# An LSTM kernel with attention and experts beside it: the experts' second layer earlier in each block of steps, and two element-wise jobs moved on GpSimd

## The chip, the core and the metric

The kernel runs on one core of a Trainium2 chip. A core has five engines with instruction queues of their own: TensorE (PE in the profile; its weight loads are the rows named PEld), VectorE (DVE), ScalarE (ACT), GpSimd (POOL) and SyncE (SP, which only issues DMAs here). They run side by side and wait for one another through semaphores. SBUF is the on-chip memory that all of them use; PSUM is where TensorE writes its products, in banks of 512 fp32 columns by 128 partitions.

The metric is the time of one execution on the device in microseconds. The kernel before was run three times: 562.15, 564.23 and 564.39 us, median 564.23 us.

## The reference

Four layers are applied one after another to `x`, which has 4 sequences of 256 steps and 128 features, each with a residual:

```python
x = x + attention(x, cond)   # 16 heads of 64; each token attends to the conditioning vector and to tokens t-1, t, t+1
x = x + rnn(x)               # h = tanh(x_t @ Wx + b + h @ Wh), 256 steps
x = x + lstm(x)              # a = x_t @ Wx + b + h @ Wh; i, f, o = sigmoid, g = tanh; c = f*c + i*g; h = o*tanh(c)
x = x + experts(x)           # 4 experts and a shared one: gelu(x @ w1 + b1) @ w2 + b2, hidden width 512;
                             # the weights of the best two of the 4 experts come from means over the sequence
```

All is fp32. The two recurrences are serial: each step of the LSTM needs the hidden state of the step before.

## The kernel before, in words

Features lie on the 128 partitions, tokens on the columns. The sequence is cut into 8 chunks of 32 steps, that is of 128 columns (32 steps by 4 sequences). The program is a pipeline of **iterations** `i` of 32 **slots** `s`; one slot is one LSTM step. In iteration `i` the LSTM works on chunk `i`, the simple recurrence is 22 steps ahead, the attention prepares chunk `i + 2`, and the experts work on chunk `i - 1`, which the LSTM has finished. Iterations -2 and -1 fill the pipeline, 0 has no experts yet, 1 and 5 are written out, 2 to 4 are a hardware loop, 6 and 7 have no attention any more, and 8 does the experts of the last chunk alone.

In every slot each engine runs the LSTM step first, and then what the tables of slots give it. The function `iteration` of each engine has that order; nothing is reordered at run time.

- **The LSTM step** (functions `lstm`, L566 to L578 on TensorE): 8 matmuls of 4 columns with `h_hi` (L573) and 4 with `h_lo` (L577), which together carry the hidden state in two fp16 parts; ScalarE turns the gates into `cell` (L756); VectorE makes `cell_prod` (L1077) and the new `cell` (L1080), both from SBUF alone; ScalarE makes the tanh (L769, into PSUM); VectorE makes `h_hi` (L1084), `h_full` (L1086) and `h_lo` (L1089). The start of `h_hi` is used below as the mark of a step. TensorE's slot `s` begins with the matmuls that need the `h_hi` of slot `s - 1`; what it does after them in slot `s` stands before the matmuls of slot `s + 1`, and can so delay the `h_hi` of slot `s + 1`.
- **The recurrence** (L590, L592 on TensorE, L744 and L745 on ScalarE, `r_lo` at L840 on GpSimd): three more matmuls of 4 columns in a slot, up to slot 9 of iteration 7.
- **The attention of a chunk**, in 8 blocks of 128 channels: keys and queries in slots 0 to 7 (L481, L488; they use `k_bank` and `q_bank`), their products on GpSimd in slots 4 to 11 (`prod`, L800, 128x384), scores on TensorE in slots 8 to 13 (L503), softmax from slot 16, weights spread on TensorE in slots 22 to 29 (L535, into `q_bank` and `h_bank` in turn), multiplied with the values on VectorE (`term`, L1046), added up on GpSimd (`pair` and `att`, L815 and L818, function `add_terms`), and projected on TensorE in slots 24 to 31 (L541).
- **The inputs of the two recurrences**: for the simple one, in slots 10 and 26 (L548, L550, before the recurrence's own matmuls); for the LSTM, `x1` = `x0` + `r_full` (function `residual1`, L1060 on VectorE, in slots 10 and 26), and then five matmuls from `x1`, one with the biases (L555) and four with the gates' weights (L557), in slots 11 to 14 and 28 to 31.
- **The experts of a chunk** (20 units in each layer: 5 experts by 4 blocks of the hidden width; a unit is one fp32 matmul of 128 columns, two rows of the profile). The table `BESIDE_LSTM` (L137) gives how many units each slot takes: the first layer (L604, with the gelu at L727 on ScalarE) two in each of slots 0 to 9, the second (L616) two in each of slots 16 to 19 and one in each of slots 20 to 31. All experts of the second layer add up in `y_bank`; ScalarE takes an expert's sum away (L737) before the next may begin, which is the wait on `y_ready` in `expert_out`.

GpSimd's order in a slot is `r_lo`, then a wait for this slot's `cell` where it has a product or terms to do, then those. In slot `22 + cb` it waits for `cell` and then for the `term` that VectorE makes after the LSTM step of the same slot.

Of the kernel before, what the change touches and what calls it, by code (L numbers as in the profile page):

```python
# [41 lines left out]
B = 4  # L42
# [81 lines left out]
class Experts:  # L124
# [7 lines left out]
    def units(self, s):  # L132
# [4 lines left out]
BESIDE_LSTM = Experts([(layer, n) for layer in (W1, W2) for n in range(NET)],  # L137
                      [2] * 10 + [0] * 6 + [2] * 4 + [1] * 12)
ALONE = Experts([(W1, 0), (W1, 1), (W2, 0), (W1, 2), (W2, 1), (W1, 3), (W2, 2), (W1, 4), (W2, 3), (W2, 4)], [4] * 10)
# [25 lines left out]
def program(nc, xT, cond_vecs, rows, wq, wk, wv, wo, w_rx, w_rh, w_lx, w_lh, gate_w, time_w, fw1, fw2,  # L165
            biases, bias_of, scales, identity, ones_head, spread, lower, out):
    with ExitStack() as ctx:
# [127 lines left out]
        def y_ps(c, n):  # L295

            if isinstance(c, int) and c == NCHUNK - 1:
                return (k_bank, q_bank)[n % 2][:, 0:CHUNK]
            return y_bank[:, 0:CHUNK]

# [27 lines left out]
        def cols(buf, start, n):  # L328
            return buf[:, bass.ds(start, n)]
# [101 lines left out]
        def _(pe):  # L431
# [91 lines left out]
            def spread_weights(c, cb):  # L523

                if cb == 0:
                    pe.wait_ge(alpha_rows_ready, c + 1)
                    pe.wait_ge(q_ready, CB * c + CB)
                else:
                    need(pe, term_ready, CB * c + cb - 1)
                    if cb == 1 and not (isinstance(c, int) and c < NCHUNK and c <= 2):  # L530
                        pe.wait_ge(gel_ready, NET * HB * (c - 2))
                    if isinstance(c, int) and c == 0 and cb == 1:
                        pe.wait_ge(av_out_ready, 1)
# [73 lines left out]
            def expert_out(c, n, hb):  # L607
                if hb == 0:
                    if isinstance(c, int) and c == NCHUNK - 1:
                        pe.wait_ge(y_ready, NET * c + max(n - 1, 0))  # L610
                    elif n == 0:
                        pe.wait_ge(gel_ready, NET * HB * (c + 1))
                    else:
                        pe.wait_ge(y_ready, NET * c + n)
                pe.wait_ge(gel_ready, NET * HB * c + HB * n + hb + 1)
# [178 lines left out]
        def _(pool):  # L794
# [17 lines left out]
            def add_terms(c, cb):  # L812
# [5 lines left out]
                pool.tensor_tensor(att[:, cb % NATT, :], pair[:], term[:, cb % 2, 2, :], ALU.add).then_inc(att_ready, 1)  # L818

            def keep_x2(c, half):  # L820

# [10 lines left out]
            def iteration(i, do_lstm, do_rec, do_attn, do_experts):  # L832
                experts = experts_of(i)
                key_slot, prod_slot, score_slot, softmax_slot, spread_slot, apply_slot, out_slot = attention_slots(i)
                for s in range(STEPS):
                    r = rec_step(i, s) if do_rec else None
                    if r is not None:
                        pool.wait_ge(r_full_ready, r + 1)
                        ring = ring_of(r, s)
                        pool.tensor_tensor(r_lo[:], r_full[:, ring, :], r_hi[:], ALU.subtract).then_inc(r_lo_ready, 1)  # L840
                    if do_attn:
                        if do_lstm and (0 <= s - prod_slot < CB or 0 <= s - apply_slot < CB):
                            pool.wait_ge(cell_ready, STEPS * i + s + 1)
                        if 0 <= s - prod_slot < CB:
                            products(i + 2, s - prod_slot)
                        if s == softmax_slot + 3:
                            base(i + 2)
                        if 0 <= s - apply_slot < CB:
                            add_terms(i + 2, s - apply_slot)
                    if do_experts:  # L850
# [8 lines left out]
        def _(dve):  # L859
# [194 lines left out]

            def residual1(k, half):

                dve.wait_ge(r_full_ready, HALF * k + HALF)
                need(dve, xwl_done, k - 1)
                need(dve, x2_ready, k - 1)
                dve.tensor_tensor(x1[:, half * HALF:(half + 1) * HALF, :],  # L1060
                                  cols(x0, HTOK * k, HTOK).rearrange("p (t b) -> p t b", b=B),
                                  r_full[:, half * HALF:(half + 1) * HALF, :], ALU.add).then_inc(x1_ready, 1)

            def residual2(i, half):
# [109 lines left out]
            def iteration(i, do_lstm, do_rec, do_attn, do_experts):  # L1174
# [5 lines left out]
                for s in range(STEPS):  # L1180
                    if do_lstm:
                        lstm(i, s)
                        if s in X2_SLOTS:
                            residual2(i, X2_SLOTS[s])
                    if do_rec:
                        k = block_of(i, X1_SLOTS, s)
                        if k is not None:
                            residual1(k, k_half(k, X1_SLOTS, s))
                    if do_attn:
# [94 lines left out]
```

## Time and profile before

| | |
|---|---|
| runs | 562.15, 564.23, 564.39 us |
| the profiled execution, its own time | 562.49 us |
| its span, first to last instruction | 560.7 us |
| mean granted TensorE clock over the span | 0.612 of 2.4 GHz |
| TensorE busy (matmul, weight load) | 86%, 73% |
| VectorE, ScalarE, GpSimd busy | 58%, 40%, 32% |

The span leaves out 1.8 us around the first and last instruction. A share of busy time is a mean over stages with different limits, so it does not tell what ends a step; the timeline of single steps does. The granted clock is at one of two levels, 0.5 (1.2 GHz) and 1.0 (2.4 GHz), and changes between them several times in an iteration's course. The rows that matter are shown further below.

### The profile page before, as it was taken

Reading aid. Unit: us, or ns where it says so; the run is one execution under the profiler, and the core shown is the slowest. Engines: PE = TensorE matmul, PEld = TensorE weight load, DVE = VectorE, ACT = ScalarE, POOL = GpSimd, SP = SyncE. Lnnn points to the kernel's source line nnn. Section 1 sums busy time; section 2 is a strip of 40 time slices with the busy share of each in tenths; the row PEclk is TensorE's granted clock in tenths of the full one; section 3 lists DMA queues with packets and bytes.
Section 4 is the critical chain, followed back from the end, with each engine's and each line's share of the span. In section 5 each row is a group of like instructions: output and inputs, shape, how many; then the busy total and the mean of one; then the engine's idle time right before and its main releaser. Section 6 shows DMA issues by size and latency. Waiting matters only on the chain.

```text
span 560.7 us, 16534 instructions
## 1 busy us (share of the span) xinstructions
PE 479.6 (86%) x5723; PEld 411.3 (73%) x5723; DVE 323.7 (58%) x1749; ACT 225.7 (40%) x1319; POOL 180.3 (32%) x483
## 2 busy tenths in 40 slices
PE   5738699869989999999989999998999988978692
PEld 5437388558867997798779977897789766866582
DVE  2966136567656665676567555767565444444427
ACT  1302214322834364336433554355434533542342
POOL 0506664325342534152515261426143111100000
PEclk9858555555965577557855595569555555555558
DMA  7710000000000000000000000000000000000001
GB/s 231 205 38 1 1 1 2 2 2 2 2 3 1 2 4 2 3 2 1 0 0 0 0 0 0 0 2 3 1 2 3 1 3 1 1 4 1 0 1 38
DMA packets 8136, 7.90 MB, mean 14 GB/s; under 512 B 1831, under 2 KB 6572, under 8 KB 8076
## 3 DMA queue, kind: packets, MB, share of 16 engines
q1 hardware_dynamic: 8076, 7.13, 4.4%
q8 instruction: 34, 0.56, 0.4%
q14 instruction: 26, 0.21, 0.1%
HBM read 6.61 MB, written 0.52 MB: 13 GB/s over the span
## 4 chain that ended last, share of the span: by engine, by line
PE 60%; DVE 19%; ACT 10%; issue 6%; POOL 3%; DMA 1%; ACTq 0%; SPq 0%; DVEq 0%; POOLq 0%
PE gates_bank L573 11%; PE y_bank L616 9%; PE gates_bank L577 6%; PE h_bank L604 5%; PE k_bank L541 4%; DVE cell L1080 4%; ACT cell_bank L769 3%; PE k_bank L481 3%; DVE cell_prod L1077 3%; DVE h_hi L1084 3%; PE y_bank L604 3%; ACT cell L756 3%; PE gates_bank L557 3%; PE k_bank L503 3%; PE q_bank L488 2%
## 5 line engine op out<-in xcount | busy, mean ns | idle before, releaser
L573 PEld LDWEIGHTS gates_bank<-h_hi,wl_parts 128*128 128x128 f16 x2040 | 81.7, 106 | 75.1 <-DVE h_hi L1084 70.5
L573 PE MATMUL gates_bank<-h_hi,wl_parts 128*128 128x4 f16 x2040 | 95.3, 169 | 36.0 <-DVE h_hi L1084 34.8
L840 POOL TENSOR_TENSOR r_lo<-r_full,r_hi 128x4 f16<-128x4 f32 x256 | 51.6, 202 | 215.4 <-ACT r_full L745 213.3
L1077 DVE SCALAR_TENSOR_TENSOR cell_prod<-cell 128x8 f32<-128x8 f32 x256 | 45.1, 176 | 100.2 <-ACT cell L756 96.3
L756 ACT ACTIVATE cell<-gates_bank 128x16 f32<-128x16 f32 x256 | 47.3, 185 | 132.8 <-PE gates_bank L577 125.1
L616 PE MATMUL y_bank<-gel,fw_s 128*128 128x128 f32 x280 | 92.8, 456 | 0.9 <-ACT y_all L737 0.7
L769 ACT ACTIVATE cell_bank<-cell 128x4 f32<-128x4 f32 x256 | 45.4, 177 | 88.5 <-DVE cell L1080 88.5
L1084 DVE SCALAR_TENSOR_TENSOR h_hi<-cell,cell_bank 128x4 f16<-128x4 f32 x256 | 40.4, 158 | 63.5 <-ACT cell_bank L769 63.5
L800 POOL TENSOR_TENSOR prod<-q_s,kd_s 128x384 f32<-128x384 f32 x64 | 64.0, 1001 | 28.4 <-ACT q_s L697 14.7
L616 PEld LDWEIGHTS y_bank<-gel,fw_s 128*128 128x128 f32 x280 | 70.6, 324 | 2.2 <-ACT y_all L737 1.4
L577 PE MATMUL gates_bank<-h_lo,wl_parts 128*128 128x4 f16 x1020 | 66.3, 169 | 0.0
L1080 DVE SCALAR_TENSOR_TENSOR cell<-cell_prod 128x4 f32<-128x4 f32 x256 | 52.6, 206 | 8.7
L744 ACT ACTIVATE r_hi<-rec_bank 128x4 f16<-128x4 f32 x256 | 44.7, 175 | 26.2 <-PE rec_bank L592 23.1
L590 PE MATMUL rec_bank<-r_hi,wr_parts 128*128 128x4 f16 x510 | 50.0, 168 | 1.8 <-ACT r_full L745 1.6
L541 PE MATMUL k_bank<-att,wo_s 128*128 128x128 f32 x128 | 46.1, 461 | 1.3 <-POOL att L818 1.3
L604 PE MATMUL h_bank<-x,fw_s 128*128 128x128 f32 x160 | 45.4, 376 | 1.6 <-DVE x L1070 0.9
L1089 DVE TENSOR_TENSOR h_lo<-cell_bank,h_hi 128x4 f16<-128x4 f32 x256 | 41.5, 162 | 8.9
L577 PEld LDWEIGHTS gates_bank<-h_lo,wl_parts 128*128 128x128 f16 x1020 | 46.2, 105 | 0.1
L592 PE MATMUL rec_bank<-r_lo,wr_parts 128*128 128x4 f16 x255 | 42.5, 167 | 1.3 <-POOL r_lo L840 0.7
L745 ACT ACTIVATE r_full<-rec_bank 128x4 f32<-128x4 f32 x256 | 43.4, 169 | 0.0
L815 POOL TENSOR_TENSOR pair<-term 128x128 f32<-128x128 f32 x64 | 29.2, 456 | 41.5 <-DVE term L1046 31.7
L590 PEld LDWEIGHTS rec_bank<-r_hi,wr_parts 128*128 128x128 f16 x510 | 37.0, 109 | 5.3 <-ACT r_full L745 2.6
(199 smaller groups left out, 881.0 us busy)
## 6 DMA issues: line engine op xcount, KB each, us to landing
fw_s<-in_fw SPq DMA_DIRECT2D x10, 256.0 KB
x_in<-in_xT SPq DMA_DIRECT2D x1, 512.0 KB, 3.6
wk_s<-in_wk SPq DMA_DIRECT2D x1, 512.0 KB, 4.3
wv_s<-in_wv SPq DMA_DIRECT2D x1, 512.0 KB, 5.8
wq_s<-in_wq SPq DMA_DIRECT2D x1, 512.0 KB, 5.8
wo_s<-in_wo SPq DMA_DIRECT2D x1, 512.0 KB, 6.6
out_y<-acc SPq DMA_DIRECT2D x1, 448.0 KB, 3.2
spread_f<-in_spread SPq DMA_DIRECT2D x6, 64.0 KB, 4.3
```

Of the source, the lines that this page charges most:

```text
L541: pe.matmul(proj_ps, wo_s[:, cb, :], att[:, cb % NATT, :], start=(cb == 0), stop=(cb == CB - 1)).then_inc(proj_done, 1)
L573: pe.matmul(gates_ps[half][:, gate, col, :], wl_parts[:, part, gate * P:(gate + 1) * P], h_hi[:], start=False, stop=False, skip_group_chec ...
L577: last = pe.matmul(gates_ps[half][:, gate, col, :], wl_parts[:, 0, gate * P:(gate + 1) * P], h_lo[:], start=False, stop=True, skip_group_c ...
L590: pe.matmul(dst, wr_parts[:, part, :], r_hi[:], start=False, stop=False, skip_group_check=True)
L604: pe.matmul(hid_ps[hb % 2], fw1_s[:, n, hb * P:(hb + 1) * P], x2[:, :, :], start=True, stop=True).then_inc(hid_done, 1)
L616: pe.matmul(y_ps(c, n), fw2_s[:, n, hb, :], gel[:, n % NHID, hb, :], start=(hb == 0), stop=(hb == HB - 1)).then_inc(y_done, 1)
L756: act.activation(cell[:, 0:4, :], gates_ps[s // HALF][:, :, s % HALF, :], ACT.Tanh, scale=lstm_back).then_inc(gates_ready, 1)
L769: act.activation(cell_tanh, cell[:, 4, :], ACT.Tanh, scale=0.5).then_inc(cell_tanh_ready, 1)
L800: pool.tensor_tensor(prod[:, cb % NPROD, :, :], repeat_mid(q_s[:, cb, :], 3), window(kd_s[:, cb, :]), ALU.mult).then_inc(prod_ready, 1)
L1077: dve.scalar_tensor_tensor(cell_prod[:], cell[:, 0:2, :], 1.0, cell[:, 3:5, :], ALU.add, ALU.mult).then_inc(cell_prod_ready, 1)
L1080: dve.scalar_tensor_tensor(cell[:, 4, :], cell_prod[:, 1, :], 0.5, cell_prod[:, 0, :], ALU.mult, ALU.add).then_inc(cell_ready, 1)
L1084: dve.scalar_tensor_tensor(h_hi[:], cell[:, 2, :], 1.0, cell_tanh, ALU.add, ALU.mult).then_inc(h_hi_ready, 1)
```

## The change

Three things are done.

1. The second layer of the experts moves: two units in each of slots 10 and 11, three in each of slots 12 to 16, one in slot 17, and none after. So that an expert need not wait for ScalarE to take the one before it away, odd experts add up in `q_bank`, which the queries of slots 0 to 7 have left and the spread weights of slot 22 need again. The waits are changed to fit: an expert waits for the one two before it; the first odd expert waits for the queries of the chunk to be read; the first spread matmul waits for the last odd expert to be read.
2. `residual1`, which forms `x1`, goes from VectorE to GpSimd, in the same slots 10 and 26. Beside the LSTM it waits for the slot's `cell` first. It stands after `r_lo` and before the slot's product or terms.
3. Beside the LSTM, GpSimd adds the terms one slot later (slots 23 to 30 in place of 22 to 29), after that slot's `cell`.

```diff
 BESIDE_LSTM = Experts([(layer, n) for layer in (W1, W2) for n in range(NET)],
-                      [2] * 10 + [0] * 6 + [2] * 4 + [1] * 12)
+                      [2] * 10 + [2, 2] + [3] * 5 + [1] + [0] * 14)
...
-            return y_bank[:, 0:CHUNK]
+            return (y_bank, q_bank)[n % 2][:, 0:CHUNK]
...
                     pe.wait_ge(q_ready, CB * c + CB)
+                    if not (isinstance(c, int) and c <= 2):
+                        pe.wait_ge(y_ready, NET * (c - 2) - 1)
...
-                        pe.wait_ge(y_ready, NET * c + n)
+                        need(pe, y_ready, NET * c + n - 1)
+                        if n == 1 and not (isinstance(c, int) and c + 3 >= NCHUNK):
+                            pe.wait_ge(q_ready, CB * (c + 3) + CB)
...
+            def residual1(k, half):
+
+                pool.wait_ge(r_full_ready, HALF * k + HALF)
+                need(pool, xwl_done, k - 1)
+                need(pool, x2_ready, k - 1)
+                pool.tensor_tensor(x1[:, half * HALF:(half + 1) * HALF, :],
+                                  cols(x0, HTOK * k, HTOK).rearrange("p (t b) -> p t b", b=B),
+                                  r_full[:, half * HALF:(half + 1) * HALF, :], ALU.add).then_inc(x1_ready, 1)
...
+                    sum_slot = apply_slot + 1 if do_lstm else apply_slot
+                    k = block_of(i, X1_SLOTS, s) if do_rec else None
+                    if do_lstm and (k is not None or do_attn and (0 <= s - prod_slot < CB or 0 <= s - sum_slot < CB)):
+                        pool.wait_ge(cell_ready, STEPS * i + s + 1)
+                    if k is not None:
+                        residual1(k, k_half(k, X1_SLOTS, s))
                     if do_attn:
-                        if do_lstm and (0 <= s - prod_slot < CB or 0 <= s - apply_slot < CB):
-                            pool.wait_ge(cell_ready, STEPS * i + s + 1)
...
-                        if 0 <= s - apply_slot < CB:
-                            add_terms(i + 2, s - apply_slot)
+                        if 0 <= s - sum_slot < CB:
+                            add_terms(i + 2, s - sum_slot)
```

The function `residual1` and its call are taken out of VectorE's part.

What TensorE does in slot 12 of the loop, before the change. `prod` holds the attention's products, `x,wlx_s` is an input matmul of the LSTM:

```order
L573 MATMUL gates_bank<-h_hi,wl_parts 128x4 x8
L577 MATMUL gates_bank<-h_lo,wl_parts 128x4 x4
L588 REGISTER_ALU
L590 MATMUL rec_bank<-r_hi,wr_parts 128x4 x2
L592 MATMUL rec_bank<-r_lo,wr_parts 128x4
L503 MATMUL k_bank<-prod,ones_head_s 16x128 x3
L557 MATMUL gates_bank<-x,wlx_s 128x64
```

The same slot in the changed kernel (its lines are two to four higher). `gel,fw_s` is a unit of the experts' second layer:

```order
L575 MATMUL gates_bank<-h_hi,wl_parts 128x4 x8
L579 MATMUL gates_bank<-h_lo,wl_parts 128x4 x4
L590 REGISTER_ALU
L592 MATMUL rec_bank<-r_hi,wr_parts 128x4 x2
L594 MATMUL rec_bank<-r_lo,wr_parts 128x4
L503 MATMUL k_bank<-prod,ones_head_s 16x128 x3
L620 MATMUL q_bank<-gel,fw_s 128x128 x3
L559 MATMUL gates_bank<-x,wlx_s 128x64
```

Three units now stand between the scores and the LSTM's input, and ahead of the next step's `h_hi` matmuls; in slots 22 to 31 the unit that stood behind `att,wo_s` is gone.

What GpSimd does in slots 9 to 11 of an iteration that is written out, in the changed kernel (before, the row of `x` is not there):

```order
L804 TENSOR_TENSOR prod<-q_s,kd_s 128x384
L853 TENSOR_TENSOR r_lo<-r_full,r_hi 128x4
L829 TENSOR_TENSOR x<-x,r_full 128x64
L804 TENSOR_TENSOR prod<-q_s,kd_s 128x384
L853 TENSOR_TENSOR r_lo<-r_full,r_hi 128x4
L804 TENSOR_TENSOR prod<-q_s,kd_s 128x384
```

The addition that forms `x1` stands ahead of slot 10's product, and both stand ahead of slot 11's `r_lo`.

## Rows read from the trace of the kernel before

**Rows 1.** The page: the span, and the granted clock in 40 slices, in tenths.

```profile
span 560.7 us, 16534 instructions
...
PEclk9858555555965577557855595569555555555558
```

**Rows 2.** Stretches: length, busy us (count) of PE, PEld, DVE, ACT, POOL, PEclk, DMA.

```profile
258.70:275.80 17.10, 15.67 (x254) 13.54 (x254) 10.97 (x65) 11.44 (x65) 9.24 (x18) 1.00 0.00 0
...
293.80:310.90 17.10, 16.70 (x201) 15.79 (x201) 12.11 (x56) 5.44 (x38) 8.94 (x26) 0.50 0.00 0
312.80:320.20 7.40, 7.40 (x73) 7.21 (x72) 3.89 (x23) 4.61 (x21) 0.76 (x4) 0.50 0.00 0
```

**Rows 3.** The same view, slots 10 to 17 of iterations 6 and 7 (eight steps each).

```profile
445.50:458.70 13.20, 9.99 (x141) 8.58 (x141) 6.24 (x42) 4.45 (x33) 1.81 (x9) 0.50 0.01 2
498.20:511.10 12.90, 9.49 (x117) 8.00 (x117) 5.98 (x41) 3.37 (x17) 0.00 (x0) 0.50 0.01 3
```

**Rows 4.** Timeline of VectorE, slots 22 and 31 of iteration 0, then of iteration 3.

```profile
121.93 0.16 DVE L1084 SCALAR_TENSOR_TENSOR h_hi<-cell,cell_bank 128x4 f16<-128x4 f32 x1 [0.24 <-ACT cell_bank L769]
...
137.99 0.16 DVE L1084 SCALAR_TENSOR_TENSOR h_hi<-cell,cell_bank 128x4 f16<-128x4 f32 x1 [0.24 <-ACT cell_bank L769]
...
293.77 0.16 DVE L1084 SCALAR_TENSOR_TENSOR h_hi<-cell,cell_bank 128x4 f16<-128x4 f32 x1 [0.24 <-ACT cell_bank L769]
...
310.87 0.16 DVE L1084 SCALAR_TENSOR_TENSOR h_hi<-cell,cell_bank 128x4 f16<-128x4 f32 x1 [0.24 <-ACT cell_bank L769]
```

**Rows 5.** Timeline of TensorE's weight loads at 1.2 GHz, iteration 3, slots 12, 27 and 29.

```profile
276.26 0.14 PEld L503 LDWEIGHTS k_bank<-prod,ones_head_s 128*16 128x16 f32 x6
276.81 0.50 PEld L557 LDWEIGHTS gates_bank<-x,wlx_s 128*128 128x128 f32 x2 [0.41 <-issue]
...
301.30 0.52 PEld L573 LDWEIGHTS gates_bank<-h_hi,wl_parts 128*128 128x128 f16 x8
...
301.94 0.24 PEld L535 LDWEIGHTS h_bank<-alpha_rows,spread_s 96*128 96x128 f16 x3
302.13 0.55 PEld L541 LDWEIGHTS k_bank<-att,wo_s 128*128 128x128 f32 x2
302.56 0.55 PEld L616 LDWEIGHTS y_bank<-gel,fw_s 128*128 128x128 f32 x2
...
307.07 0.55 PEld L557 LDWEIGHTS gates_bank<-x,wlx_s 128*128 128x128 f32 x2
307.47 0.18 PEld L573 LDWEIGHTS gates_bank<-h_hi,wl_parts 128*128 128x128 f16 x1
```

**Rows 6.** The same view at 2.4 GHz, iteration 4, slot 7.

```profile
323.30 0.30 PEld L604 LDWEIGHTS h_bank<-x,fw_s 128*128 128x128 f32 x2
323.53 0.30 PEld L604 LDWEIGHTS y_bank<-x,fw_s 128*128 128x128 f32 x2
```

**Rows 7.** Timeline of VectorE and GpSimd: slot 22 of iteration 0, slots 10, 11 and 24 of iteration 3.

```profile
122.97 0.45 POOL L815 TENSOR_TENSOR pair<-term 128x128 f32<-128x128 f32 x1 [1.29 <-issue]
123.14 0.30 DVE L1080 SCALAR_TENSOR_TENSOR cell<-cell_prod 128x4 f32<-128x4 f32 x1
...
273.89 1.00 POOL L800 TENSOR_TENSOR prod<-q_s,kd_s 128x384 f32<-128x384 f32 x1
274.22 0.75 DVE L1060 TENSOR_TENSOR x<-x,r_full 128x64 f32<-128x64 f32 x1 [0.18 <-issue]
...
274.89 0.17 DVE L1077 SCALAR_TENSOR_TENSOR cell_prod<-cell 128x8 f32<-128x8 f32 x1
...
275.10 0.16 DVE L1080 SCALAR_TENSOR_TENSOR cell<-cell_prod 128x4 f32<-128x4 f32 x1
...
275.56 0.99 POOL L800 TENSOR_TENSOR prod<-q_s,kd_s 128x384 f32<-128x384 f32 x1 [0.51 <-DVE cell L1080]
...
299.59 0.30 POOL L824 COPY x_all<-x 128x64 f32 x1
```

**Rows 8.** Timeline of TensorE, slot 18 of iteration 3: the second expert's first unit.

```profile
286.38 1.23 PE L616 MATMUL y_bank<-gel,fw_s 128*128 128x128 f32 x4 [0.16 <-ACT y_all L737]
```

More of the change, by code:

```diff
@@ L1053, in residual0 @@
                                          ALU.add).then_inc(x0_ready, 1)
[L1055 to L1062, printed above, removed]
             def residual2(i, half):
@@ L1184, in iteration @@
                             residual2(i, X2_SLOTS[s])
[L1185 to L1188, printed above, removed]
                     if do_attn:
```

## The prediction, made before the changed kernel was run

> **What bounds the kernel now.** I read the page first: 560.7 us of span, TensorE's clock at full speed in few slices and at half in the rest [rows 1]. Then the timeline of single steps, since the LSTM is serial. Where nothing else is in the way a step takes 1.64 us: eight steps of iteration 6 fill 13.20 us with TensorE busy for 9.99 of it, and eight of iteration 7 fill 12.90 us (1.61 each) [rows 3]. That floor is the round from `h_hi` over the gates, two tanhs and three VectorE operations; this change does not touch it. Eight chunks of 32 steps at 1.64 us would be 420 us; what steps take above the floor is what can be won or lost.
>
> There is such an excess in slots 22 to 31. The nine steps from slot 22 to slot 31 take 17.10 us in iteration 3 (293.77 to 310.87), and TensorE is busy for 16.70 us of that stretch, at 1.2 GHz [rows 2, 4]. In iteration 0, which has the same attention but no experts, they take 16.06 us (121.93 to 137.99) [rows 4].
>
> Then the clock. In iteration 3 it is at 2.4 GHz over 258.70 to 275.80, that is from slot 2 to slot 11, where the slots get thin, and at 1.2 GHz in slots 22 to 31 [rows 2]. In iteration 4 it is still at 1.2 GHz over the first 7.40 us, with TensorE busy throughout [rows 2]. All through slots 10 to 17 of iterations 6 and 7 it is at 1.2 GHz [rows 3], as in all slices there [rows 1].
>
> **The prices.** At 1.2 GHz TensorE's own matmuls of a step (LSTM and recurrence) take 0.64 us of its queue (301.30 to 301.94), an fp32 unit of 128 columns 0.43 (302.13 to 302.56), a gate of the LSTM's input 0.40 (307.07 to 307.47), a block of scores 0.55 (276.26 to 276.81) [rows 5]. At 2.4 GHz a unit takes 0.23 [rows 6]. A slot costs what TensorE needs in it, where that is over the floor.
>
> **Part by part.**
>
> *Units leave slots 22 to 31* (iterations 1 to 5). Without them the nine steps become those of iteration 0: 16.06 in place of 17.10 [rows 4], about 1.0 us each, **-5.1**. Bounds: 0, if the stretch is bound by something else, and 19 us, if all nine steps fell to 1.64 (2.3 us each, and the collisions below gone in iteration 0 too, far off, since the attention stays).
>
> *Terms behind the cell.* Now `pair` starts just before the next step's `cell`, which then takes 0.30 us in place of 0.16; beside a product, `x1` took 0.75 [rows 7]. So a VectorE operation with both inputs in SBUF stands until GpSimd's operation is over. Started behind `cell`, `pair` and `att` (0.45 each and a gap) end about when the next `cell_prod` begins. In iterations 0, 1 and 5 I take four steps by 0.12 less slack elsewhere, 0.4 each: **-1.2**. In the loop, where registers hold the counts of the waits, GpSimd's job starts 0.30 us after `cell` has ended (275.26, then the product at 275.56 [rows 7]), so `att` still touches `cell_prod`: 0. Slot 26, where `x1` now goes ahead of `pair`: **+0.2** in all. Bounds: -3 and +1.
>
> *`x1` on GpSimd, slot 10.* By its neighbours (the copy of the same 128x64 took 0.30, `pair` with twice the columns 0.45 [rows 7]) it takes 0.30 us. The product of 1.00 us behind it starts later by that; it ended at 274.89, exactly when `cell_prod` could begin [rows 7], although `x1` waited too. So `cell_prod` is later by 0.35 in iterations 0, 1 and 5, and by 0.45 in the loop with its address work: **+2.4**. What VectorE saves is inside the same wait. Behind the product stand slot 11's `r_lo` and, on TensorE, slot 12's recurrence; both have 0.6 us to spare. Bounds: 0, if GpSimd slips it in, and 4.5 (0.75 six times).
>
> *Units in slots 10 to 17, iterations 1 to 5.* If the clock stays up, slot 12 holds 0.64 + three units at 0.23 + scores and a gate at half their price (0.28 and 0.20) = 1.81 us at most, 1.73 with some overlap; slots 12 and 13 are over the floor by about 0.12, the others not: **+1.2** over five iterations. Slot 18's wait for ScalarE of 0.16 us [rows 8] goes, three times: **-0.5**. That the clock stays up is my choice: the clock now falls after slots with no unit at all, and these slots get as much fp32 work as slots 4 to 9, in which it stayed up.
>
> *The same in iterations 6 and 7*, which run at 1.2 GHz [rows 3]. Now two units fit: 0.64 + 0.86 = 1.50. Three do not: slots 15 and 16 take 0.64 + 1.29 = 1.93, slots 12 to 14 with a gate 2.33, slot 11 with two units, a gate and the biases 2.03, slot 10 with the recurrence's input some 1.94. Above 1.64 that is 0.58 + 2.07 + 0.39 + 0.30 = 3.3 us in iteration 6. In iteration 7, with no recurrence (0.1 less) and a floor of 1.61, 2.6 us. Nothing is won back: slots 18 to 31 there were at the floor already. Together **+6.0**. Bounds: 0, if the clock rises there, and 6.5.
>
> *Prologue.* In iteration -1 one `x1` of 0.30 us stands on GpSimd between terms that are its limit: **+0.3**. The extra waits on TensorE (`q_ready`, `y_ready`) cost nothing: the queries are read by slot 8, the odd experts four slots before slot 22. ScalarE's 128-column read of an expert falls in the gap before the next gates, as it does now. The last iteration is unchanged.
>
> **The sum:** -5.1 - 1.2 + 0.2 + 2.4 + 1.2 - 0.5 + 6.0 + 0.3 = +3.3 us. The profiled execution took 562.49, so 565.8; the median of the runs is 564.23, so 567.5. The moment at which the clock rises differs from run to run, and so I take a value between: **566.5 us**. About 0.5% (2.8 us) is what a measurement of this kernel can tell from no change.
>
> **The rivals.**
>
> *The clock falls where it does now* (chance 0.1). The stretch at 2.4 GHz ends at 275.80 although TensorE had been busy for 15.67 of its 17.10 us [rows 2], so being busy is not enough, and in the loop slot 10 gets longer. From slot 12 on, each slot is then over the floor: twice 0.64 + 0.55 + 1.29 + 0.40 - 1.65 = 1.23, then 0.68, 0.8 and 0.28, 4.2 us in an iteration, 21 in five, less the 1.2 above: 565.8 + 19.8 = 586 us. If it falls in some iterations only, something between.
>
> *The clock rises in iterations 6 and 7* (0.2), at the price of faster units: three units at 0.23 fit the floor, 5 us of the 6.0 are not paid, and 566.5 becomes 561.5; with a cheaper `x1` 560. For it speaks that TensorE would be busy nearly all the time in slots 10 to 16. Against it: in 293.80 to 310.90 it was busy for 16.70 of 17.10 us and stayed at 1.2 GHz [rows 2]. In the Trainium skill, "TensorE: Matmul & The Clock Gate", section "What's actually happening", the throttled state is the default and activity releases it; by that rule the denser slots would be released and the time would be the 561.5 of this rival. The row of the busy stretch that stayed at 1.2 GHz disagrees, so I give it this chance and no more.
>
> *GpSimd hides `x1`* (0.15): it is formed in GpSimd's idle time before the product without moving it, the 2.4 us are not paid, 564 us, no change.
>
> My forecast has 0.55, half of it on either side of +0.5%. **The range** is 560 to 577: it takes in the second and third rivals, the bounds of `x1` and of the collisions, and a clock that falls early in two iterations, and leaves out most of the first rival. Chances: faster by over 0.5% 0.20, within 0.5% 0.41, slower by over 0.5% 0.39.
>
> **What would show it.** Right: slots 10 to 17 of iterations 1 to 5 at a granted clock of 1.00; slots 22 to 31 at about 16.0 us for nine steps; slots 12 to 14 of iteration 6 at 2.3 us a step and a clock of 0.50; slot 10's step at 2.0 to 2.4 us with `cell_prod` held by the product. Wrong: a clock that falls in slot 11 or 12 (first rival), one that rises in iteration 6 or 7 (second), or nine steps from slot 22 that stay at 17.

## The result, and the profile after

The changed kernel took 557.48 us (median of four runs, 556.83 to 559.24), the kernel before 564.1 us on the same chip. The ratio is 0.9894, 95% interval 0.9867 to 0.9921: faster by 1.1%. The profiled execution took 557.26 us, 5.2 less than the 562.49 of the one before. The prediction was 566.5 us with a range from 560 to 577; its sum was +3.3 us where the traces show -5.2. The medians below leave out one run of table_back (569.01 us) and one of late_fill2 (554.77 us), which fell into a slower state.

The page of the changed kernel, to be held against [rows 1]: span, and granted clock in tenths.

```profile
span 555.5 us, 16534 instructions
...
PEclk9857555555896589657975896579755565556557
```

The mean granted clock over the span is 0.669 where it was 0.612. One stretch at 2.4 GHz and slots 22 to 30 of the same iteration, then slots 10 to 17 of iterations 6 and 7 (columns: length, busy us and count of PE, PEld, DVE, ACT, POOL, granted clock, DMA):

```profile
256.20:283.50 27.30, 24.78 (x398) 21.57 (x398) 15.78 (x97) 16.45 (x93) 11.61 (x25) 1.00 0.00 0
289.77:305.34 15.57, 13.74 (x184) 12.22 (x184) 10.93 (x55) 4.56 (x36) 9.74 (x28) 0.50 0.00 0
436.44:451.90 15.46, 13.70 (x168) 13.03 (x167) 6.00 (x41) 6.00 (x37) 2.06 (x10) 0.61 0.01 2
...
491.45:506.28 14.83, 12.90 (x143) 12.10 (x142) 5.80 (x41) 4.96 (x21) 0.15 (x1) 0.62 0.01 2
```

In iteration 3 the clock is at 2.4 GHz for 27.30 us, up to slot 18, where it was 17.10 us up to slot 11 [rows 2]. The nine steps from slot 22 to slot 31 take 15.57 us in place of 17.10 [rows 2], less even than the 16.06 that iteration 0 took without experts [rows 4]. Slots 10 to 17 of iterations 6 and 7 take 15.46 and 14.83 us in place of 13.20 and 12.90 [rows 3]; the clock there was up only for 3.4 us, from slot 15 to slot 17.

Then two places on GpSimd and VectorE. Slots 10 and 11 of iteration 3, `x1` on GpSimd (L829), the product behind it, and the next step's `cell_prod` and `cell`:

```profile
269.94 0.32 POOL L829 TENSOR_TENSOR x<-x,r_full 128x64 f32<-128x64 f32 x1 [0.18 <-issue]
270.22 1.00 POOL L804 TENSOR_TENSOR prod<-q_s,kd_s 128x384 f32<-128x384 f32 x1
...
270.72 0.52 DVE L1085 SCALAR_TENSOR_TENSOR cell_prod<-cell 128x8 f32<-128x8 f32 x1 [0.70 <-ACT cell L760]
271.27 0.16 DVE L1088 SCALAR_TENSOR_TENSOR cell<-cell_prod 128x4 f32<-128x4 f32 x1
```

`cell_prod` starts at 270.72, takes 0.52 us in place of 0.17, and ends at 271.24, just after the product's end at 271.22. So VectorE stood until GpSimd's operation was over, as the prediction read from the trace before.

That is the port that the Trainium skill tells of ("SBUF — State Buffer", section "SBUF: two separate sides"): VectorE and GpSimd share a pair of ports as an exclusive lock, held for a whole instruction, which VectorE needs for two SBUF inputs when GpSimd reads SBUF. The rows agree: 0.52 us in place of 0.17, ended 0.02 us after the product.

Slot 23, with `pair` and `att` one slot later than before; the first row is the `cell` that GpSimd waits for, the last the next step's `cell_prod`:

```profile
290.99 0.20 DVE L1088 SCALAR_TENSOR_TENSOR cell<-cell_prod 128x4 f32<-128x4 f32 x1
...
291.27 0.45 POOL L819 TENSOR_TENSOR pair<-term 128x128 f32<-128x128 f32 x1
291.87 0.46 POOL L822 TENSOR_TENSOR att<-pair,term 128x128 f32<-128x128 f32 x1
...
292.44 0.17 DVE L1085 SCALAR_TENSOR_TENSOR cell_prod<-cell 128x8 f32<-128x8 f32 x1
```

`pair` starts 0.08 us after `cell` has ended at 291.19, and `att` ends at 292.33, 0.11 us before `cell_prod` begins. In the loop too the two no longer meet, in all these slots but one. In slot 26 `x1` stands ahead of `pair`, and the next step's `cell` takes 0.37 us:

```profile
296.86 0.32 POOL L829 TENSOR_TENSOR x<-x,r_full 128x64 f32<-128x64 f32 x1
297.14 0.46 POOL L819 TENSOR_TENSOR pair<-term 128x128 f32<-128x128 f32 x1
297.74 0.46 POOL L822 TENSOR_TENSOR att<-pair,term 128x128 f32<-128x128 f32 x1
...
297.85 0.37 DVE L1088 SCALAR_TENSOR_TENSOR cell<-cell_prod 128x4 f32<-128x4 f32 x1
```

### The profile page after: what moved, and what is told of

Same layout as the page of the kernel before. It is cut to its first block, busy times and chain, and to the rows that moved or that the text cites. A ratio compares the mean times of both kernels' runs of the same rounds, so it can differ in the third digit from the quotient of the medians.

```text
span 555.5 us, 16534 instructions
## 1 busy us (share of the span) xinstructions
PE 439.2 (79%) x5723; PEld 381.5 (69%) x5723; DVE 311.4 (56%) x1733; ACT 225.2 (41%) x1319; POOL 187.8 (34%) x499
## 4 chain that ended last, share of the span: by engine, by line
PE 51%; DVE 23%; ACT 11%; issue 8%; POOL 6%; DMA 1%; POOLq 0%; SPq 0%; DVEq 0%; ACTq 0%
PE gates_bank L575 9%; PE gates_bank L579 5%; DVE cell L1088 5%; PE h_bank L606 5%; DVE cell_prod L1085 4%; ACT cell_bank L773 4%; ACT cell L760 4%; DVE h_hi L1092 4%; PE q_bank L620 3%; PE k_bank L543 3%; PE k_bank L481 3%; PE y_bank L606 3%; PE y_bank L620 3%; PE k_bank L503 3%; PE gates_bank L559 2%
## 5 line engine op out<-in xcount | busy, mean ns | idle before, releaser
L1088 DVE SCALAR_TENSOR_TENSOR cell<-cell_prod 128x4 f32<-128x4 f32 x256 | 47.5, 186 | 8.7
L1094 DVE SCALAR_TENSOR_TENSOR cell_bank<-cell,cell_bank 128x4 f32<-128x4 f32 x256 | 40.8, 159 | 0.0
L606 PE MATMUL y_bank<-x,fw_s 128*128 128x128 f32 x160 | 39.8, 340 | 0.0
L543 PEld LDWEIGHTS k_bank<-att,wo_s 128*128 128x128 f32 x128 | 32.1, 309 | 8.8 <-POOL att L822 8.3
```

The lines of the kernel that those rows point to most:

```text
L543: pe.matmul(proj_ps, wo_s[:, cb, :], att[:, cb % NATT, :], start=(cb == 0), stop=(cb == CB - 1)).then_inc(proj_done, 1)
L606: pe.matmul(hid_ps[hb % 2], fw1_s[:, n, hb * P:(hb + 1) * P], x2[:, :, :], start=True, stop=True).then_inc(hid_done, 1)
L1088: dve.scalar_tensor_tensor(cell[:, 4, :], cell_prod[:, 1, :], 0.5, cell_prod[:, 0, :], ALU.mult, ALU.add).then_inc(cell_ready, 1)
```

## The experiments

Parts of the change were undone one at a time, then the clock, the second bank and the load of TensorE were tried by themselves. Ratios are to the kernel before on the same chip. Runs of one kernel spread over 1.5 us (table_alone, 558.35 to 559.88) to 6.8 us (late_fill2, 545.0 to 551.84), and the traces show one thing that moves by itself: the clock rises at another moment in each execution. In iteration 1 that is anywhere between 142.4 us, in late_fill3, and 151.5 us, in x1_vector. It moves in the prologue too: the first `h_hi` starts between 83.8 and 84.5 us in nine of the fifteen traces and between 85.8 and 86.1 us in the other six, where the last rise before 30 us comes at 25.1 us or later (in the nine at 24.1 or earlier); both groups have kernels with `x1` on either engine. So single steps of the traces are read beside the medians.

**table_alone**: both GpSimd parts undone; only the table and the second bank differ from the kernel before.

```diff
-                    sum_slot = apply_slot + 1 if do_lstm else apply_slot
+                    sum_slot = apply_slot
...
-                    if k is not None:
-                        residual1(k, k_half(k, X1_SLOTS, s))
```

(and `residual1` on VectorE, as before the change)

> The changed kernel (557.5 us) with both GpSimd parts undone, so that only the second layer's table and its second bank differ from the kernel before (564.2 us). Theory: the parts are not independent. What slots 22 to 31 hold at the end of a step is TensorE's queue as long as the units are there, and only without them do GpSimd's adds count. Then the nine steps from slot 22 take 15.8 us in the loop (15.57 + 0.37 of the terms undone - 0.16 of x1 undone) and 16.1 in iterations 1 and 5, that is 1.0 to 1.3 less than before, slot 31 gives another 0.2 to 0.3, and the time is 557.5 + 3.1 - 2.5 = 558 us. Rival, the prediction's terms for this part alone: -5.1 + 1.2 - 0.5 + 6.0, 565.8 us. Second rival: x1 on VectorE costs what the medians say (nothing), 560 to 561 us.

558.76 us, ratio 0.9916 (0.9892 to 0.9941). Slots 22 to 31 of iteration 3:

```profile
291.83:307.79 15.96, 13.99 (x184) 12.39 (x184) 11.45 (x55) 4.64 (x36) 8.94 (x27) 0.50 0.00 0
```

The table alone takes 1.0 to 1.1 us off the nine steps of each iteration from 1 to 5, 5.5 in all, and a further 0.8 between slot 31 and the next slot 0. By the ratios (0.9916 against 0.9894) it is most of the gain.

**table_back**: the old table, all in one bank, with both GpSimd parts kept.

```diff
-                      [2] * 10 + [2, 2] + [3] * 5 + [1] + [0] * 14)
+                      [2] * 10 + [0] * 6 + [2] * 4 + [1] * 12)
...
-            return (y_bank, q_bank)[n % 2][:, 0:CHUNK]
+            return y_bank[:, 0:CHUNK]
```

> The changed kernel (557.5 us) with one part undone: the experts' second layer stands in slots 16 to 31 again, all in the one bank; x1 on GpSimd and the later terms stay. Theory, from the steps of the two traces: slots 22 to 31 longer by 1.0 us in iterations 1 to 5 (+5), slots 31 to 0 by 0.16 (+0.8), the clock at 1.2 GHz from slot 11 on, which makes the plain steps up to slot 18 0.04 longer (+1.2), iterations 6 and 7 at the floor again (-4.3): about 560 us, slots 10 to 17 of iteration 6 at 13.3 us. Rival, the prediction's terms: +5.1 - 1.2 + 0.5 - 6.0 = -1.6, 556 us. Where the two GpSimd parts alone make the gain, 557.5 us or less.

561.71 us, ratio 0.9958 (0.9935 to 0.9981). The same stretch of iteration 3:

```profile
296.58:313.47 16.89, 16.64 (x201) 15.61 (x201) 10.75 (x54) 5.27 (x38) 9.62 (x27) 0.50 0.00 0
```

With the units in the slots the GpSimd parts move the nine steps from 17.10 only to 16.89: TensorE is busy for 16.64 of it, and it is the limit. Without the units (table_alone against the changed kernel) they take 15.96 to 15.57. In slot 31 the kernel with the old table also takes 0.07 to 0.27 us longer than the kernel before, 0.7 in five iterations, so that its steps outside the prologue, slots 0 to 9 and the tail add up to -0.3 us; in the changed kernel the same parts take off 2.1 (slots 10 and 22 to 30, against table_alone). By the steps the parts are worth more together than one by one. The medians do not show this: the two ratios, 0.9916 and 0.9958, multiply to 0.9874, and the changed kernel is at 0.9894 (0.9867 to 0.9921).

**terms_same_slot**: the terms again in slots 22 to 29.

```diff
-                    sum_slot = apply_slot + 1 if do_lstm else apply_slot
+                    sum_slot = apply_slot
```

> The changed kernel (557.5 us) with one part undone: GpSimd adds the terms in the slot of their product again (22 to 29). Theory: pair and att then run beside the next step's cell and cell_prod in the loop too, 0.1 to 0.2 us in each of five or six steps; slots 22 to 31 longer by 0.4 to 0.7 us in each of iterations 0 to 5, together +2.5 to +4: 560 to 561.5 us. Rival, the prediction's term: 0.4 in iterations 0, 1 and 5 and nothing in the loop, 558.7 us. Second rival: the units were all that mattered in slots 22 to 31; 557.5 us.

560.01 us, ratio 0.9914 (0.9885 to 0.9942). Slot 22 of iteration 3, VectorE and GpSimd:

```profile
295.74 0.17 DVE L1085 SCALAR_TENSOR_TENSOR cell_prod<-cell 128x8 f32<-128x8 f32 x1
295.94 0.32 DVE L1088 SCALAR_TENSOR_TENSOR cell<-cell_prod 128x4 f32<-128x4 f32 x1
...
295.79 0.45 POOL L819 TENSOR_TENSOR pair<-term 128x128 f32<-128x128 f32 x1 [1.24 <-issue]
```

`cell` waits for `pair` (0.32 us in place of the 0.20 above) and this step takes 1.77 us in place of 1.66. Over iterations 0 to 5 the nine steps are 3.1 us longer, 0.35 to 0.38 of it in each pass of the loop, for which the prediction had nothing.

**x1_vector**, and **late_x1** (late_even, below, with the same edit): `residual1` on VectorE again.

> The changed kernel (557.5 us) with one part undone: x1 is formed on VectorE again, in slots 10 and 26. Theory: on GpSimd x1 moves slot 10's product by some 0.35 us, but on VectorE it stood behind the product and held cell_prod for some 0.15 to 0.2 us more, so that slot 10 loses only 0.15 to 0.2 by the move; in slot 26 the move takes an operation off VectorE's path and gains about 0.3. Undone: slot 10 is shorter by 0.15 in iterations 0 to 6 (-1.0 us), slot 26 longer by 0.3 in iterations 0 to 5 (+1.8): about 558.3 us. Rival, the prediction's terms: the move costs 2.4 us in slot 10 and 0.2 in slot 26, so undone 554.9 us. Second rival: all that slot 26 gained came from the units that left it; then undone 556.5 us.

> The kernel late_even (553.6 us) with x1 on VectorE, as before the change. Theory: the steps of x1_vector against those of the changed kernel showed 1.1 us less in slot 10 and 1.4 us less in slots 26 to 31, over all iterations, and the rest of its difference was the moment at which the clock rises. So 553.6 - 2.5 = 551.1 us. Rival: the medians, by which x1 on VectorE made no difference (557.5 and 557.5): 553.6 us.

x1_vector took 557.51 us, ratio 0.9872 (0.9841 to 0.9902); late_x1 554.71 us, ratio 0.9848 (0.9808 to 0.9887), where late_even had 553.61. Both are inconclusive by their times. The steps say that `x1` on VectorE is cheaper by 1.1 us in slot 10 (0.13 to 0.15 written out, 0.21 or 0.22 in the loop) and by 1.4 us in slots 26 to 31, six iterations together. Against that, in both executions the clock rose later, first in the prologue (at 25.2 us, in the changed kernel at 17.3 and in late_even at 16.6), which alone makes 1.7 and 2.1 us. The pair was repeated where the clock moves only in iteration 1 (late_fill3, below).

**late_even**: another table in iterations 6 and 7.

```diff
+LATE = Experts([(layer, n) for layer in (W1, W2) for n in range(NET)],
+               [2] * 10 + [1] * 5 + [2] * 7 + [1] + [0] * 9)
...
+    if isinstance(i, int) and i >= NCHUNK - 2:
+        return ALONE if i == NCHUNK else LATE
```

> The changed kernel (557.5 us), but iterations 6 and 7, where the clock is at 1.2 GHz in slots 10 to 15, take their second layer in another table: one unit in each of slots 10 to 14, where the LSTM's input stands too, two in each of slots 15 to 21, one in slot 22. Theory: what these two iterations lose (steps of 1.8 to 2.2 us in slots 10 to 15) is the queue of TensorE alone, three units at 0.41 us beside the gates. With one or two units each slot fits into the floor of 1.64, all but slot 10, where x1 holds the product's place: -4.2 us, 553.3 us; slots 10 to 17 of iteration 6 at 13.3 us in place of 15.6. Rival: the steps are held by ScalarE taking the experts' sums or by GpSimd's x1; then 556 to 557.5 us. Second rival: without the stretch of 3.4 us at 2.4 GHz in slot 16 of both iterations something later gets slower; then 554 to 555 us.

553.61 us, ratio 0.9818 (0.9789 to 0.9847): as expected, and faster than both kernels by more than the intervals. Slots 10 to 17 of iterations 6 and 7:

```profile
435.69:448.81 13.12, 12.90 (x154) 11.27 (x153) 6.01 (x40) 4.79 (x35) 2.04 (x10) 0.50 0.00 1
488.32:501.23 12.91, 12.30 (x129) 10.62 (x129) 5.81 (x40) 3.70 (x19) 0.16 (x1) 0.50 0.01 3
```

TensorE is busy for 12.90 of 13.12 us in iteration 6, at 1.2 GHz throughout, and every step is at the floor, slot 10 too. The same 20 units cost 4 us in one table and nothing in the other: which slot a unit stands in decides its price.

**gap**: in iterations 1 to 5 no units in slots 10 to 13, three in slots 14 to 19, two in slot 20.

```diff
-                      [2] * 10 + [2, 2] + [3] * 5 + [1] + [0] * 14)
+                      [2] * 10 + [0] * 4 + [3] * 6 + [2] + [0] * 11)
```

> The changed kernel (557.5 us), but in iterations 1 to 5 the second layer's units stand four slots later: none in slots 10 to 13, three in each of slots 14 to 19, two in slot 20. Iterations 6 and 7 keep the changed table. Theory: the clock stays at 2.4 GHz up to slot 18 of the changed kernel only because TensorE has the units to do there. Without them in slots 10 to 13 it falls at slot 11 or 12, as before the change, and three units of 0.41 us beside 0.64 make slots 15 to 19 0.24 longer each and slot 14, with a gate, 0.55; the plain steps lose 0.04 each: +2 us in an iteration, +9 to 10 in five, 566 to 567 us. Rival: something else of the change keeps the clock up, or the stretch has a length of its own; then it stays at 1.00 to slot 18 or beyond, and the time is 556 to 558 us.

567.1 us, ratio 1.0058 (1.0031 to 1.0084). Iteration 5, slots 5 to 12 and slots 14 to 19:

```profile
381.96:395.40 13.44, 11.16 (x204) 9.32 (x205) 8.29 (x50) 6.92 (x42) 8.41 (x15) 1.00 0.01 3
397.88:409.83 11.95, 11.95 (x132) 11.60 (x130) 6.40 (x39) 4.97 (x30) 1.55 (x7) 0.50 0.01 1
```

The clock falls in slot 12 here and in slots 10 or 11 of iterations 1 to 4, about as before the change, and slots 14 to 19 are one full queue at 1.2 GHz, 2.19 and 2.29 us in slots 14 and 15, where a gate and the turning of the scores (`k_bank<-identity_s,score_rows`) stand beside them, 1.87 in the others. (In iterations 2 and 3 it came back for a few slots, at slots 16 and 18.) So it is the units in slots 10 to 13 that hold the clock in the changed kernel: with them it stayed up to slot 17 or 18, without them it fell in slots 10 to 12.

**one_bank**: the change with `y_bank` alone, and so with the old waits.

```diff
-            return (y_bank, q_bank)[n % 2][:, 0:CHUNK]
+            return y_bank[:, 0:CHUNK]
...
-                        need(pe, y_ready, NET * c + n - 1)
+                        pe.wait_ge(y_ready, NET * c + n)
```

> The changed kernel (557.5 us), but all experts of the second layer add up in the one bank again, so that each waits until ScalarE has taken the one before. Theory: where an expert ends and the next begins in the same slot (slots 13 and 14), TensorE waits for ScalarE's read, which stands behind the tanh of the cell: from about 274.7 to 275.6 in slot 13 of iteration 3, with two units and a gate still to come, 0.8 us in each of these two slots and 0.1 in slot 16; 1.7 us in each of seven iterations, +12, 569 us. Rival: the wait falls into TensorE's idle time, 557.5 to 559 us, and the second bank was not needed.

575.28 us, ratio 1.0219 (1.0191 to 1.0247). TensorE and ScalarE in slot 13 of iteration 5:

```profile
397.69 0.49 PE L616 MATMUL y_bank<-gel,fw_s 128*128 128x128 f32 x2
398.75 0.71 PE L616 MATMUL y_bank<-gel,fw_s 128*128 128x128 f32 x4 [0.57 <-ACT y_all L737]
...
398.02 0.18 ACT L769 ACTIVATE cell_bank<-cell 128x4 f32<-128x4 f32 x1 [0.32 <-DVE cell L1084]
398.22 0.48 ACT L737 ACTIVATE y_all<-y_bank,vec 128x128 f32<-128x128 f32 x1
```

The next expert's units wait until ScalarE has read the one before, a read of 0.48 us that stands behind the tanh of the cell, and the next step's gates stand behind them: slots 13 and 14 take 2.56 and 2.40 us. Without the second bank the new table would be a loss. The expectation of 569 us was too low: where the clock fell early, slots 15 and 16 got longer too (1.96 and 2.21 us in iteration 5).

**fill**, **late_fill2**, **late_fill2_x1**, **late_fill3_x1**, **late_fill3**: units are added that are no part of the computation, products of constant weights into a bank that nobody reads, in iterations 1 to 5. late_fill2 is late_even with a better placing of them; "x1" has `x1` on VectorE; "3" has two added units in each of slots 24 to 31. The diff is that of the last two; fill has none in slot 17.

```diff
+FILLER = {17: 2, **{s: 3 for s in range(18, 24)}, **{s: 2 for s in range(24, 32)}}
...
+                for _ in range(FILLER.get(s, 0)):
+                    pe.matmul((q_bank if s == 17 else y_bank)[:, 0:CHUNK], fw1_s[:, 0, 0:P], fw1_s[:, 0, P:2 * P],
+                              start=True, stop=True, skip_group_check=True)
```

> The changed kernel (557.5 us) with work added that is no part of the computation: in iterations 1 to 5 three units in each of slots 18 to 23 and two in each of slots 24 to 31, products of constant weights into the second layer's bank, which nobody reads. Theory: as long as TensorE has units to do, the clock stays up. Once risen in iteration 1 it then stays at 1.00 to iteration 6; slots 18 to 23 are 0.04 shorter each, slots 24 to 31 some 0.1, and slots 0 to 3, which take 8.6 us in iteration 3, about 2 us shorter in all: 3 us in each of four or five iterations, 542 to 546 us. Rival: the clock falls at slot 18 all the same. Then three units of 0.41 beside 0.64 make slots 18 to 23 0.25 longer and two make slots 24 to 31 about 0.8 longer: +8 us in an iteration, 590 to 600 us. Between them: it holds over slots 18 to 23 and falls in slots 24 to 31: 575 to 590 us.

553.96 us, ratio 0.9849 (0.981 to 0.9889): faster than the changed kernel by the median, though the intervals overlap, and by less than expected. Slots 2 to 16, 18 to 23 and 26 to 30 of iteration 5:

```profile
362.28:388.50 26.22, 23.56 (x381) 20.74 (x379) 16.09 (x101) 15.20 (x88) 11.18 (x24) 1.00 0.01 2
390.16:401.92 11.76, 11.76 (x137) 11.39 (x136) 6.48 (x38) 3.16 (x25) 2.63 (x10) 0.50 0.01 1
405.41:413.85 8.44, 7.73 (x125) 7.20 (x124) 5.89 (x29) 2.46 (x20) 6.13 (x18) 1.00 0.01 3
```

The gain in slots 0 to 3 came (6.8 to 6.9 us in iterations 2 to 5, where the changed kernel took 8.2 to 8.9), but the clock fell once in every iteration, in slot 17, which has a single unit, and rose again in slots 19 to 24. The added units in between were paid for at 1.2 GHz.

> late_even (553.6 us) with added units as in fill, which are no part of the computation, but placed so that the clock should not fall around slots 16 to 20, where it fell in fill: two in slot 17 (in the queries' bank), three in each of slots 18 to 23, two in slots 24, 25 and 28 to 31, one in slots 26 and 27. Theory: it then stays at 1.00 from iteration 1 to the end of iteration 5; the 4.2 us that slots 18 to 26 of fill took longer than in the changed kernel are not paid, and iterations 6 and 7 save their 4.2: 554.0 - 4.2 - 4.2 = 545.6 us. Rival: it falls at slot 18 whatever TensorE does there, since slot 16 and 17 are followed by a stretch without scores or gates: 549 to 550 us.

548.65 us, ratio 0.9713 (0.9679 to 0.9747). The fall in slot 17 is gone. A new one comes in slot 27 of iterations 1 and 4, in the second of the two slots with a single added unit. Against late_fill3 below, the first costs 3.6 us (2.3 to the end of the iteration, 1.3 in slots 0 to 9 of the next) and the second 1.9. Iteration 4, slots 23 to 27 and then 27 to 30:

```profile
347.00:353.60 6.60, 5.97 (x94) 5.04 (x94) 5.07 (x25) 2.04 (x16) 4.73 (x14) 1.00 0.00 0
353.80:360.40 6.60, 6.60 (x75) 6.48 (x74) 3.46 (x17) 1.52 (x12) 3.09 (x10) 0.50 0.00 0
```

> late_fill2 with x1 on VectorE. Where the clock is up all the time, its rise no longer shifts slots 0 to 4, and the part of x1 can be seen by itself. Theory, from the steps: 2.5 us less than late_fill2, 543 us. Rival, from the medians of x1_vector and late_x1 (0 and +1 us): the same as late_fill2 or 1 us more.

544.0 us, ratio 0.9643 (0.9608 to 0.9677). The profiled execution has the same single units in slots 26 and 27 and had no such fall, so this pair does not tell the part of `x1` either.

> late_fill2_x1 (544.0 us), with two added units in slots 26 and 27 too, in place of one. Theory: in late_fill2 the clock fell in slot 28 of iterations 1 and 4, behind the two slots with one unit, and each fall cost some 2 us; in some runs of late_fill2_x1 it will have fallen too, which is their spread of 540.7 to 546.3 us. With two units it stays up in every run: 542 to 543 us, runs within 3 us of one another. Rival: the median of late_fill2_x1 is already without such falls, and a second unit of 0.23 us makes slots 26 and 27, at 1.62 to 1.84, longer by 0.1 each: 545 us.

542.23 us (540.15 to 545.24), ratio 0.9615 (0.9583 to 0.9646): the best version. The median is as expected. The runs still differ by 5 us: three with a mean granted clock of 0.795 took 540.15 to 541.12 us, three at 0.784 to 0.787 took 543.34 to 545.24. The traced run, of the second kind, has its first rise in iteration 1 at 150.7 us. Its page, and slots 22 to 31 of iteration 3:

```profile
span 542.4 us, 17254 instructions
...
PEclk9957555555599999999999999999997555555567
```

```profile
150.70:413.40 262.70, 245.22 (x3826) 217.48 (x3822) 169.65 (x986) 127.78 (x798) 113.40 (x296) 1.00 0.01 2
286.97:301.95 14.98, 14.39 (x222) 12.81 (x221) 10.83 (x55) 4.60 (x36) 9.33 (x27) 1.00 0.00 0
```

From 150.70 to 413.40 the clock never falls. Slots 22 to 31 take 14.98 us, and slots 0 to 3 of iteration 3 take 6.8 us where the changed kernel takes 8.65.

> late_fill3_x1 (542.2 us) with x1 on GpSimd, as the change has it. With two added units in every slot from 24 to 31 the clock should stay up from iteration 1 to the end of iteration 5 in both, so that nothing but x1 differs. Theory, from the steps: 1.1 us more in slot 10 and about 1.1 more in slots 26 to 31, over all iterations: 544.4 us. Rival, from the medians of the first pair (no difference): 542.2 us.

545.96 us, ratio 0.9698 (0.9671 to 0.9724), whose interval lies above that of late_fill3_x1: `x1` on GpSimd costs 3.7 us by the medians, which come from two chips (4.7 by the ratios), and 2.7 us by the steps that the clock's first rise does not touch (1.06 in slot 10, 1.67 in slots 26 to 31, over six iterations). The two traced runs by themselves do not show it, 543.61 and 544.17 us, since the clock rose at 142.4 us in the first and at 150.7 in the second. Runs with the same mean clock do: the two at 0.795 and 0.796 took 543.57 and 543.61 us, 2.4 to 3.5 more than the three of late_fill3_x1 at 0.795. That settles the part of `x1`: a loss, in a kernel where its cost is not hidden by the moment of the clock's rise.

## Why the prediction was wrong

Its terms against what the profiled executions show (change against before, and table_alone between the two where parts are told apart):

| term | predicted | measured |
|---|---|---|
| units leave slots 22 to 31, nine steps, iterations 1 to 5 | -5.1 | -5.5 |
| slot 31 to the next slot 0 | none | -0.8 |
| GpSimd's two parts in slots 22 to 31, six iterations | -1.0 | -3.1 |
| slot 18's wait | -0.5 | -0.5 |
| `x1` in slot 10 | +2.4 | +1.0 |
| slots 11 to 17, iterations 1 to 5 | +1.2 | +0.1 |
| iterations 6 and 7 | +6.0 | +4.4 |
| prologue | +0.3 | +0.4 |
| slots 0 to 9 (moment of the rise) and the tail | 0 | -1.2 |
| sum | +3.3 | -5.2 |

*The step that failed in its mechanism* is "Terms behind the cell", where it gave the loop nothing because "`att` still touches `cell_prod`". It does not: `att` ends at 292.33 and `cell_prod` starts at 292.44. The prediction took the 0.30 us that slot 11's product starts after its `cell` and carried it to the terms; `pair` starts 0.08 us after its `cell` (slots 23 to 25 and 28 to 30 of the loop), as in the iterations that are written out. In the changed kernel's loop too slot 11's product starts 0.3 us after its `cell`. Why the product waits longer no run shows. terms_same_slot shows 0.35 to 0.38 us an iteration in the loop, and in iterations 1 and 5 0.76 where 0.4 was put. Without `x1` beside them the later terms take off 4.5 us (x1_vector against table_alone) where -1.2 was put; `x1` in slots 26 to 31 gives back 1.4 to 1.7 of it where +0.2 was put. Together that is 2.1 of the 8.5 us.

*A second step failed in slot 10*, "What VectorE saves is inside the same wait". The product does hold `cell_prod`, and it starts later, by 0.35 us in the loop and 0.27 where the code is written out, not by 0.45 and 0.35. But `x1` on VectorE had itself stood behind the product, with `cell_prod` behind it: `cell_prod` ended 0.17 us after the product (275.06 and 274.89 [rows 7]), and now it ends 0.02 after it. So a step loses 0.13 to 0.21 us, +1.0 in all and not +2.4. The price of `x1` as a part, 2.5 to 2.7 us measured and 2.6 put, was right by luck: more than half of it lies in slots 26 to 31.

*Three terms had the right mechanism and a wrong size, all on the same side.* In iterations 6 and 7 the clock stayed at 1.2 GHz in slots 10 to 14; three units took 1.24 us and a gate 0.31, not 1.29 and 0.40, as the weight loads of slot 13 in iteration 6 show. That is 1.6 us in all, of which about 0.5 is slot 16, which the risen clock brought to the floor. The 4.4 us belong to this execution: with the same table in these iterations they were 3.1 in x1_vector, where the clock rose in slot 12 of iteration 6, and 4.7 in fill.

```profile
440.80 0.52 PEld L575 LDWEIGHTS gates_bank<-h_hi,wl_parts 128*128 128x128 f16 x8
...
441.43 0.50 PEld L620 LDWEIGHTS q_bank<-gel,fw_s 128*128 128x128 f32 x2
441.81 0.97 PEld L620 LDWEIGHTS y_bank<-gel,fw_s 128*128 128x128 f32 x4
442.67 0.55 PEld L559 LDWEIGHTS gates_bank<-x,wlx_s 128*128 128x128 f32 x2
442.98 0.52 PEld L575 LDWEIGHTS gates_bank<-h_hi,wl_parts 128*128 128x128 f16 x8
```

Of slots 11 to 17, slots 12 and 13 did take 1.72 or 1.73 us (iterations 1 and 5), 0.08 over their old 1.64 where 0.12 was put, but the five others fell from 1.64 to 1.62 at the higher clock, which the prediction left out (1.1 us together). And the units left slot 31 too, which it did not count (0.8 us).

The prologue's +0.4 is no confirmation of the +0.3: from the first `att` beside it (71.28 us before, 71.50 after) to the first `h_hi` the kernels with `x1` on GpSimd take 0.16 us longer, and the other 0.2 lies ahead of it. One bound was also added up wrongly: nine steps at 1.64 us would be worth 2.3 us in each of five iterations and 1.3 in iteration 0, 13 us and not 19.

*What held.* The units alone gave the nine steps 1.0 to 1.1 us an iteration, as iteration 0 had said. The clock stayed up to slot 17 or 18 in all five iterations, and gap shows that the units do it: the first rival (586 us) did not come. The second rival came only from slot 15 to 17 of iterations 6 and 7, too late for slots 11 to 14. The third rival's time (564 us) was missed as well; GpSimd does not hide `x1`. In gap TensorE was busy for 11.95 of 11.95 us and the clock stayed at 0.50; in late_fill3_x1 it was busy for 245.22 of 262.70 us and the clock stayed at 1.00. The Trainium skill ("TensorE: Matmul & The Clock Gate", section "What's actually happening") has the throttled state as the default, which activity releases. The stretch of late_fill3_x1 agrees with it; the busy stretch of gap, read by the profile's busy time, does not.

*What stays open*: the 1.2 us in slots 0 to 9 and the tail, and the 0.2 us early in the prologue. The moment of the rise differs between executions of one kernel, and no run fixed it with the rest unchanged.

## What to carry to other kernels

Where several engines limit the same steps, price each part of a change with the others made: here GpSimd's parts were worth 0.2 us in the nine steps from slot 22 of each pass of the loop with TensorE's queue full, and 0.4 with it emptied. Put movable matmuls where the step has idle time at the clock that it will have there, which may need another table for the stages with less work (late_even, 4 us). And when an operation leaves an engine, look at what it had itself been waiting for: that wait stays or goes with it, and is not saved twice.

## What the hardware showed beyond that

Matmuls that compute nothing made the kernel faster: late_fill3_x1 has 360 more matmul instructions than the changed kernel and takes 15 us less, of which 4 come from late_even's table and about 3 from `x1`. The rest, some 8 us, goes with the clock at 1.00 for 262.70 us on end: by the steps of late_fill3 against late_even, 6.4 us in slots 0 to 9 and 1.7 in slots 22 to 30. The clock can be lost in two thin slots: with one unit in place of two in slots 26 and 27 it fell in two of five iterations of late_fill2 (3.6 and 1.9 us) and in none of late_fill2_x1. And the recurrent step itself gets only 0.02 to 0.04 us shorter at twice the clock (1.64 to 1.62 in iteration 1): from the start of `h_hi` to the start of the gates' activation, where TensorE's matmuls stand, it takes 0.79 us at 1.2 GHz and 0.78 at 2.4, and the other 0.85 us are VectorE's and ScalarE's.
